# Last stage of a graph network kernel: the two biases by two products of 512 columns, from rows 0 and 1 and rows 32 and 33 of the array

## The chip, the cores and the metric

The kernel runs on one core of a Trainium2 chip. The metric is the device time of one execution in microseconds (us), taken as the median of several runs. TensorE (PE) multiplies, VectorE (DVE), ScalarE (ACT) and GpSimd (POOL) work on tiles, SyncE (SP) starts transfers.

## The reference

Two graph layers over 50,000 nodes of 256 features and 12,500 edges, each followed by a residual sum and a layer norm. Cut to what this change touches, the last layer is

```
h  = (x + aggr) @ W_g1.T + b_g1
hn = (h - mean(h)) * rsqrt(var(h) + eps) * ln_g + ln_b
z  = relu(hn) @ W_g2.T + b_g2
out = layernorm(x + z)
```

where `aggr` is the sum of the messages of the edges that end at a node. All of it is float32.

## The kernel before

The work is done in five stages, one after the other: `setup`, `edge0`, `edge1`, `dense1`, `edge2`, `dense2`, with all engines joined between them. The change touches `setup`, where the weights are prepared once, and `dense2`, the last stage.

`dense2` goes over 98 groups of 512 nodes (NG = 98, four blocks of 128 rows each, J = 4). Each engine runs a hand-written software pipeline (`pipelined`): a list of steps, each with a lag in groups. One turn of the list is called a group's period here. The loop body holds 8 turns; the first and the last turns are written out.

A float32 product is done in float32r parts: each operand is split into a high and a low part (`_hi`, `_lo`), and `product` adds hi by hi, hi by lo and lo by hi. With a contraction of 256 (KD = 2) that is 6 matmuls of 256 columns for one block of 128 rows.

The bias is added by a seventh matmul at the start of each block (line 1238). Its left operand `ones2` (called `two_rows` in the profile) is a 128x128 tile with ones in rows 0 and 1 and zeros below; its right operand `bias2[n]` (`u_bias`, `o_bias`) holds the high part of the bias in row 0, the low part in row 1 and zeros below. `u` is the product with W_g1 and `o` the one with W_g2.

TensorE's steps in one turn, in their order:

1. `o_rows(0)`: blocks 0 and 1 of `psO` (its first bank), 2 bias matmuls and 12 others
2. `turn_hn`: 8 transposes into `psN`
3. `o_rows(1)`: blocks 2 and 3 (second bank)
4. `u_rows(0)`: blocks 0 and 1 of `psU`
5. `turn_y`: 16 transposes into `psY`, of the rows of x and of the gathered rows
6. `u_rows(1)`: blocks 2 and 3

The waits that matter: `u_rows` waits for `y_hi` (ACT) and `y_lo` (DVE, line 1306), the parts of the turned input. Each half waits until the same half of the group before has been taken out of PSUM (`summed`: for `u` by ACT's `keep_u`, line 1290; for `o` by DVE's `total_o`, line 1319).

DVE's steps in one turn: `total_o(0)`, the statistics of `u`'s first half (L1330), `y_lo_` (L1306), the statistics of `u`'s second half, `total_o(1)`, four statistics of `o`, the two variances, `h_lo_` (L1312). ACT's: `norm("o")` (L1280, waits for POOL's `f_o_shift`), `y_hi_`, `keep_u(0)`, `keep_u(1)`, `norm("u")`, `h_hi_`, the store. POOL's: two powers (L1200) and four indirect gathers (L1190).

Of the kernel before, what the change touches and what calls it, by code (L numbers as in the profile page):

```python
# [5 lines left out]
F32R = mybir.dt.float32r  # L6
I32 = mybir.dt.int32
ALU = mybir.AluOpType
ACT = mybir.ActivationFunctionType

P = 128
D = 256
HID = 512
FE = 64
KD = D // P
# [18 lines left out]
class Signals:  # L34
# [6 lines left out]
    def sem(self, name):  # L41
        self.held.append(self.nc.alloc_semaphore(self.prefix + name))
        return self.held[-1]
# [12 lines left out]
def tools(nc, ctx, prefix, turn=4):  # L56


    TURN[0] = turn

    def sb(name, shape, dt=F32):
        return ctx.enter_context(nc.sbuf_tensor(prefix + name, shape, dt))

    def ring(n, name, shape, dt=F32):
        return [sb(f"{name}{u}", shape, dt) for u in range(n)] * (turn // n)

    def ps(name, width=512):
        return ctx.enter_context(nc.psum_tensor(prefix + name, [P, width], F32))

    return sb, ring, ps, Signals(nc, ctx, prefix)  # L70


def fl(ap):

    return ap.bitcast(F32)
# [30 lines left out]
def upto(k, u, back=0, per=1, part=None):  # L106


    part = per if part is None else part
    if isinstance(k, int):  # L110
        return max(per * (TURN[0] * k + u - back) + part, 0) if TURN[0] * k + u >= back else 0
    return per * TURN[0] * k + per * (u - back) + part
# [49 lines left out]
def build_program(nc, A, out):  # L162
    ctx = ExitStack()
    with ctx:
        def dram(name, shape, dt=F32):
            return nc.dram_tensor(name, shape, dt, kind="Internal").ap()

        def sb(name, shape, dt=F32):
            return ctx.enter_context(nc.sbuf_tensor(name, shape, dt))

        x1_tab = dram("x1_tab", (NPAD, D))
        xT_tab = dram("xT_tab", (D, EPAD))
        p1_tab = dram("p1_tab", (EPAD + 1, HID))
        q2_tab = dram("q2_tab", (EPAD + 1, D))
        agg_tab = dram("agg_tab", (EPAD + 1, D))
        slot_tab = dram("slot_tab", (NPAD, 1), I32)
        idx_tab = dram("idx_tab", (P, NT * 4), I32)
        pol_tab = dram("pol_tab", (NT, P))

        def split(ctx, shapes):  # L180

            return {n: tuple(ctx.enter_context(nc.sbuf_tensor(n + part, s, F32R)) for part in ("_hi", "_lo"))
                    for n, s in shapes.items()}

        W = split(ctx, {"w1r": (P, KD, HID), "w2r": (P, KH, D), "wg1": (P, KD, D), "wg2": (P, KD, D),
                        "wc": (P, KD, D), "we1": (FE + 1, 1, D), "bc": (FE + 1, 1, D)})
        cols = {n: sb(n + "_col", (P, KD)) for n in ("ln_g", "ln_b", "ble")}
        ident = sb("ident", (P, P))
        minus_half = sb("minus_half", (P, J))
        ones2 = sb("two_rows", (P, P), F32R)  # L190
        bias2 = {n: sb(n + "_bias", (P, D), F32R) for n in "uo"}

        with ExitStack() as edges:
            W |= split(edges, {"w1l": (P, KD, HID), "w2l": (P, KH, D)})
            B = {n: edges.enter_context(nc.sbuf_tensor(n + "_row", (P, w), F32)) for n, w in (("b1", HID), ("b2", D))}
            inv_deg = edges.enter_context(nc.sbuf_tensor("inv_deg", (P, NT), F32))
            setup(nc, A, W, B, ones2, bias2, cols, ident, minus_half, idx_tab, pol_tab, slot_tab, p1_tab, q2_tab,
                  agg_tab)
            edge0(nc, A, W, B, ident, idx_tab, inv_deg, slot_tab, xT_tab, p1_tab)
            edge1(nc, A, W, B, ident, idx_tab, inv_deg, slot_tab, xT_tab, p1_tab, q2_tab)  # L200
        dense1(nc, A, W, ident, minus_half, slot_tab, p1_tab, q2_tab, x1_tab)
        edge2(nc, A, W, cols, ident, idx_tab, pol_tab, x1_tab, agg_tab)
        dense2(nc, W, ones2, bias2, cols, ident, minus_half, slot_tab, x1_tab, agg_tab, out)


def setup(nc, A, W, B, ones2, bias2, cols, ident, minus_half, idx_tab, pol_tab, slot_tab, p1_tab, q2_tab,
# [6 lines left out]
    with ctx:  # L213
        sb, _, ps, S = tools(nc, ctx, "s_")
# [20 lines left out]
        bg = {n: sb(n + "_bg", (P, D)) for n in "uo"}  # L235
        bg_hi = sb("bg_hi", (P, D), F32R)
        bg_lo = sb("bg_lo", (P, D))
        no_slot = sb("no_slot", (P, NPAD // P), I32)
        ps_wc = ps("ps_wc", KD * D)
        ps_bc = ps("ps_bc")  # L240
# [65 lines left out]
        @block.vector  # L306
        def _(dve):
            count = [0]

            def done(ins):  # L310

                count[0] += 1
                ins.then_inc(step, 1)
                dve.wait_ge(step, count[0])

            dve.wait_ge(const, 8)
            dve.wait_ge(small_in, 16 * n_small[0])
            for k in range(KD):
                done(dve.tensor_scalar(be2_wide[:, k, :], zeros[:, 0:P], be2[:, k:k + 1], None, ALU.add))
            done(dve.tensor_scalar(pol_c[:], pol_in[:], 0.0, 1.0, ALU.max, ALU.min))  # L320
            dve.tensor_scalar(pol[:, 0:NT], pol_c[:], 0.01, None, ALU.add).then_inc(pol_ok, 1)
            dve.tensor_copy(idx_i[:, :, 0], src_in[:])
            dve.tensor_copy(idx_i[:, :, 1], dst_in[:])
            dve.tensor_copy(dst_f[:], dst_in[:])
            done(dve.tensor_copy(next_f[:], next_in[:]))
            done(dve.tensor_tensor(same[:], dst_f[:], next_f[:], ALU.is_equal))
            done(dve.scalar_tensor_tensor(out=scat_f[:], in0=same[:], scalar=float(SKIP),
                                          in1=dst_f[:], op0=ALU.mult, op1=ALU.add))
            dve.tensor_copy(idx_i[:, :, 2], scat_f[:]).then_inc(idx_ok, 1)
            dve.wait_ge(pol_turned, 1)  # L330
            dve.tensor_copy(pol_t[:], ps_pol[:, 0:P]).then_inc(pol_kept, 1)
            dve.wait_ge(w_in, 16 * n_w[0])
            for name in raw:
                if name == "bc":
                    dve.wait_ge(folded, 1)
                    done(dve.tensor_copy(raw["bc"][FE:FE + 1, 0, :], ps_bc[FE:FE + 1, 0:D]))
                hi, lo = W[name]
                done(dve.tensor_copy(hi[:], raw[name][:]))
                done(dve.tensor_tensor(lo[:], raw[name][:], fl(hi[:]), ALU.subtract))
            done(dve.tensor_tensor(ones2[:], ident[:, 0:1].to_broadcast((P, P)), ident[:, 1:2].to_broadcast((P, P)),  # L340
                                   ALU.add))
            for n in "uo":
                done(dve.tensor_copy(bg_hi[:], bg[n][:]))
                done(dve.tensor_tensor(bg_lo[:], bg[n][:], fl(bg_hi[:]), ALU.subtract))
                done(dve.tensor_scalar(bg_lo[:], bg_lo[:], ident[:, 1:2], None, ALU.mult))
                done(dve.scalar_tensor_tensor(out=bias2[n][:], in0=fl(bg_hi[:]), scalar=ident[:, 0:1], in1=bg_lo[:],
                                              op0=ALU.mult, op1=ALU.add))
            hi, lo = W["wc"]
            wc = ps_wc[:].rearrange("p (k n) -> p k n", k=KD)
            done(dve.tensor_copy(hi[:], wc))  # L350
            done(dve.tensor_tensor(lo[:], wc, fl(hi[:]), ALU.subtract))
# [776 lines left out]
def dense2(nc, W, ones2, bias2, cols, ident, minus_half, slot_tab, x1_tab, agg_tab, out):  # L1128

    ctx = ExitStack()  # L1130
    with ctx:
        sb, ring, ps, S = tools(nc, ctx, "f_", 8)
# [21 lines left out]
        row_ps, summed, moments, var_ok, rooted, rstd, normed = (  # L1154
            {n: sem(a + n) for n in "uo"} for a in ("row_ps", "summed", "moments", "var_ok", "rooted", "rstd", "normed"))
# [52 lines left out]
        def _(pe):  # L1208
# [22 lines left out]
            def rows_of(n, bank, left, hi, lo, weight):  # L1231
                def part(half):
                    def stage(k, u):
                        pe.wait_ge(hi, upto(k, u))
                        pe.wait_ge(lo, upto(k, u))
                        pe.wait_ge(summed[n], upto(k, u, 1, 2, half + 1))
                        for j in (2 * half, 2 * half + 1):
                            pe.matmul(bank[:, j * D:(j + 1) * D], ones2[:], bias2[n][:], start=True, stop=False)  # L1238
                            final = product(pe, bank[:, j * D:(j + 1) * D],
                                            lambda s, c: left[s][u][:, c, j * P:(j + 1) * P],  # L1240
                                            lambda s, c: W[weight][s][:, c, :], KD, fresh=False)
                        final.then_inc(row_ps[n], 1)
                    return stage
                return part
# [152 lines left out]
```

## Time and profile before

| | before |
|---|---|
| median of 3 runs | 3418.41 us (3417.52 to 3420.65) |
| the profiled execution | 3417.36 us |
| its span, first to last instruction | 3415.6 us |
| mean granted TensorE clock | 0.972 of full speed |
| TensorE busy over the span | 3064.1 us (90%), 22455 matmuls |
| `dense2`, first to last product | from 2428.5 us to the end, 3415.6 us |

A busy TensorE is not one at its peak: a matmul's recorded duration is longer than the distance between the starts of two that follow each other, so distances of starts are what the text reads. Where a row says "x2" or "x8", it holds so many instructions in a row.

### The profile page before, as it was taken

The numbers are of one execution on the slowest core, as the hardware profiler recorded it, in microseconds if no ns is written. First come the engines' busy times: TensorE is split into PE (matmuls) and PEld (weight loads), VectorE is DVE, ScalarE is ACT, GpSimd is POOL, SyncE is SP. The second block draws the span as 40 slices with busy tenths as digits, with TensorE's granted clock in tenths as the row PEclk, the third lists the DMA queues.
The fourth block names the chain that finished last, engine by engine and source line by source line (L and its number), as shares of the span: only waits on it lengthen the run. The fifth ranks groups of instructions, "written<-read, shape, count | busy, mean of one in ns | idle before, by whom it ended". The sixth has DMA issues, their size and how long they took to land. (4 is left out here: it accounts for less than half of the span.)

```text
span 3415.6 us, 71447 instructions
## 1 busy us (share of the span) xinstructions
PE 3064.1 (90%) x22455; PEld 2853.2 (84%) x22455; DVE 2183.8 (64%) x5287; ACT 1651.5 (48%) x2843; POOL 2451.1 (72%) x2364
## 2 busy tenths in 40 slices
PE   2767799979999999999999999688699999999997
PEld 2555799969888888888888888677699999999997
DVE  5787688845555555555555555466377777777776
ACT  0221233323333333333333333344488888888887
POOL 4775788668787878787787877344577777777774
PEclk7899899989999999999999999899899999999999
DMA  4777666567666666666666665455655555555553
GB/s 122 193 214 205 163 179 179 149 170 181 176 178 182 182 174 181 173 183 182 175 180 173 181 181 151 128 163 165 131 160 161 157 164 159 157 164 160 156 164 105
DMA packets 298988, 572.12 MB, mean 168 GB/s; under 512 B 94618, under 2 KB 172832, under 8 KB 298912
## 3 DMA queue, kind: packets, MB, share of 16 engines
q0 software_dynamic: 92512, 257.11, 33.0%
q1 hardware_dynamic: 124864, 147.06, 15.1%
q10 hardware_dynamic: 81536, 167.01, 13.4%
q8 instruction: 39, 0.64, 0.1%
q14 instruction: 37, 0.30, 0.0%
HBM read 403.50 MB, written 167.49 MB: 167 GB/s over the span
## 5 line engine op out<-in xcount | busy, mean ns | idle before, releaser
L801 POOL DMA_INDIRECT d_pg<-p_tab,d_slot x392 | 398.2, 1016 | 205.7 <-issue 147.1
L1190 POOL DMA_INDIRECT f_ag<-agg_tab,f_slot x392 | 398.6, 1017 | 168.7 <-issue 154.5
L810 POOL DMA_INDIRECT d_qg<-q_tab,d_slot x392 | 392.8, 1002 | 105.5 <-issue 105.2
L888 ACT ACTIVATE d_x<-d_zs,d_shift,d_rs 128x256 f32<-128x256 f32 x392 | 203.8, 591 | 497.8 <-POOL d_shift L825 497.8
L881 ACT ACTIVATE d_hT_hi<-d_psH 128x512 fp32r<-128x512 f32 x392 | 221.5, 589 | 441.3 <-PE d_psH L153 441.3
L903 DVE TENSOR_TENSOR d_xT_lo<-d_psT,d_xT_hi 128x1024 fp32r<-128x1024 f32 x98 | 120.0, 1225 | 431.7 <-ACT d_xT_hi L873 431.7
L150 PE MATMUL d_psZ<-w2r_hi,d_hT_hi 128*128 128x256 f32 x1568 | 393.8, 283 | 0.0
L151 PE MATMUL d_psZ<-w2r_lo,d_hT_hi 128*128 128x256 f32 x1568 | 393.6, 284 | 0.0
L150 PE MATMUL d_psH<-d_xT_hi,w1r_hi 128*128 128x512 f32 x784 | 344.2, 439 | 0.0
L910 DVE SCALAR_TENSOR_TENSOR d_hT_lo<-d_psH,d_hT_hi 128x512 fp32r<-128x512 f32 x392 | 259.2, 683 | 83.1 <-ACT d_hT_hi L881 82.8
L151 PE MATMUL d_psH<-d_xT_lo,w1r_hi 128*128 128x512 f32 x784 | 310.6, 396 | 0.0
L151 PEld LDWEIGHTS d_psZ<-w2r_lo,d_hT_hi 128*128 128x128 f32 x1568 | 297.3, 190 | 8.1
L150 PEld LDWEIGHTS d_psZ<-w2r_hi,d_hT_hi 128*128 128x128 f32 x1568 | 296.3, 189 | 7.5
L159 PE MATMUL d_psH<-ident,d_pg 128*128 128x128 f32 x1568 | 241.9, 277 | 55.7 <-DVE d_hT_lo L910 49.2
L159 PEld LDWEIGHTS d_psH<-ident,d_pg 128*128 128x128 f32 x1568 | 186.8, 142 | 100.5 <-DVE d_hT_lo L910 63.1
L1319 DVE TENSOR_TENSOR f_os<-f_psO,f_x 128x512 f32<-128x512 f32 x196 | 133.8, 683 | 189.6 <-PE f_psO L153 180.9
L153 PE MATMUL d_psZ<-w2r_hi,d_hT_lo 128*128 128x256 f32 x1568 | 252.3, 284 | 0.0
L1280 ACT ACTIVATE f_o<-f_os,f_o_shift,f_o_rs 128x256 f32<-128x256 f32 x392 | 203.9, 592 | 87.8 <-POOL f_o_shift L1202 87.7
L153 PE MATMUL d_psH<-d_xT_hi,w1r_lo 128*128 128x512 f32 x784 | 244.6, 394 | 0.0
L1200 POOL TENSOR_TENSOR f_u_rs<-f_u_ve,minus_half 128x4 f32<-128x4 f32 x98 | 179.8, 1835 | 87.2 <-DVE f_u_ve L1343 87.2
L818 POOL TENSOR_TENSOR d_xb<-d_qg,d_x 128x1024 f32<-128x1024 f32 x98 | 235.7, 2405 | 4.9 <-DVE d_zs L921 2.6
L921 DVE TENSOR_TENSOR d_zs<-d_psZ,d_xb 128x512 f32<-128x512 f32 x196 | 134.6, 687 | 156.5 <-PE d_psZ L153 152.6
(194 smaller groups left out, 9645.9 us busy)
## 6 DMA issues: line engine op xcount, KB each, us to landing
d_x<-in_x SPq DMA_DIRECT2D x98, 512.0 KB, 3.8
x_tab<-d_x ACTq DMA_DIRECT2D x98, 512.0 KB
f_x<-x_tab SPq DMA_DIRECT2D x98, 512.0 KB, 6.2
out_rows<-f_o ACTq DMA_DIRECT2D x98, 512.0 KB, 3.3
p_tab<-e_p ACTq DMA_DIRECT2D x49, 512.0 KB
e_line<-in_dst_line SPq DMA_DIRECT2D x144, 128.5 KB
xT_tab<-e_xT ACTq DMA_DIRECT2D x49, 256.0 KB, 4.5
e_x<-xT_tab SPq DMA_DIRECT2D x49, 256.0 KB
```

The lines of the kernel that those rows point to most:

```text
L150: pe.matmul(ps, left(0, k), right(0, k), start=(fresh and k == 0), stop=False, skip_group_check=skip)
L151: pe.matmul(ps, left(0, k), right(1, k), start=False, stop=False, skip_group_check=skip)
L153: final = pe.matmul(ps, left(1, k), right(0, k), start=False, stop=(k == n_k - 1), skip_group_check=skip)
L159: return pe.matmul(ps, tile, ident, start=fresh, stop=closed, is_transpose=True, skip_group_check=True)
L801: pool.indirect_dma_start(out=pg[u][:, j, :], out_offset=None, in_=p1_tab, in_offset=at(slot[u][:, j:j + 1]), bounds_check=bound, oob_is_e ...
L810: pool.indirect_dma_start(out=qg[u][:, j, :], out_offset=None, in_=q2_tab, in_offset=at(slot[u][:, j:j + 1]), bounds_check=bound, oob_is_e ...
L818: pool.tensor_tensor(xb[u][:], qg[u][:], x[u][:], ALU.add).then_inc(xb_ok, 1)
L881: act.activation(hT[0][u][:, m, :], psH[m % 2][:], ACT.Relu).then_inc(h_hi, 1)
L888: final = act.activation(x1[u][:, j, :], zs[u][:, j, :], ACT.Identity, bias=shift[u][:, j:j + 1], scale=rs[u][:, j:j + 1])
L910: dve.scalar_tensor_tensor(out=hT[1][u][:, m, :], in0=psH[m % 2][:], scalar=0.0, in1=fl(hT[0][u][:, m, :]), op0=ALU.max, op1=ALU.subtract) ...
L1190: pool.indirect_dma_start(out=ag[u][:, j, :], out_offset=None, in_=agg_tab, in_offset=at(slot[u][:, j:j + 1]), bounds_check=bound, oob_is_ ...
L1280: final = act.activation(result[u][:, j, :], total[u][:, j, :], ACT.Identity, bias=shift[u][:, j:j + 1], scale=rs[u][:, j:j + 1])
```

## The change

The two bias matmuls of a half, of 128 rows and 256 columns each, are replaced. The first half issues two matmuls of 2 rows and 512 columns for both banks (its own and the second half's), and the second half issues none. The first uses rows 0 and 1 of the array and fills bank 0, the second uses rows 32 and 33 and fills bank 1. For this `ones2` gets ones in rows 32 and 33 too, and `bias2[n]` holds the bias twice, 2 x 256 columns, in rows 0 and 1 and again in rows 32 and 33. The first half now waits until both halves of the group before have been taken out. The 12 other matmuls of a half stay.

```
-        bias2 = {n: sb(n + "_bias", (P, D), F32R) for n in "uo"}
+        bias2 = {n: sb(n + "_bias", (P, 2, D), F32R) for n in "uo"}
...
+        high, low = sb("high", (P, 1)), sb("low", (P, 1))
...
-            done(dve.tensor_tensor(ones2[:], ident[:, 0:1].to_broadcast((P, P)), ident[:, 1:2].to_broadcast((P, P)),
-                                   ALU.add))
+            done(dve.tensor_tensor(high[:], ident[:, 0:1], ident[:, 32:33], ALU.add))
+            done(dve.tensor_tensor(low[:], ident[:, 1:2], ident[:, 33:34], ALU.add))
+            done(dve.tensor_tensor(ones2[:], high[:].to_broadcast((P, P)), low[:].to_broadcast((P, P)), ALU.add))
...
-                done(dve.tensor_scalar(bg_lo[:], bg_lo[:], ident[:, 1:2], None, ALU.mult))
-                done(dve.scalar_tensor_tensor(out=bias2[n][:], in0=fl(bg_hi[:]), scalar=ident[:, 0:1], in1=bg_lo[:],
-                                              op0=ALU.mult, op1=ALU.add))
+                done(dve.tensor_scalar(bg_lo[:], bg_lo[:], low[:], None, ALU.mult))
+                for i in range(2):
+                    done(dve.scalar_tensor_tensor(out=bias2[n][:, i, :], in0=fl(bg_hi[:]), scalar=high[:], in1=bg_lo[:],
+                                                  op0=ALU.mult, op1=ALU.add))
...
-                        pe.wait_ge(summed[n], upto(k, u, 1, 2, half + 1))
+                        if half == 0:
+                            pe.wait_ge(summed[n], upto(k, u, 1, 2))
+                            for i in range(2):
+                                pe.matmul(bank[:, 2 * i * D:2 * (i + 1) * D], ones2[32 * i:32 * i + 2, :],
+                                          bias2[n][32 * i:32 * i + 2, :, :].rearrange("p i d -> p (i d)"),
+                                          start=True, stop=False, skip_group_check=True)
                         for j in (2 * half, 2 * half + 1):
-                            pe.matmul(bank[:, j * D:(j + 1) * D], ones2[:], bias2[n][:], start=True, stop=False)
                             final = product(pe, bank[:, j * D:(j + 1) * D],
                                             lambda s, c: left[s][u][:, c, j * P:(j + 1) * P],
-                                            lambda s, c: W[weight][s][:, c, :], KD, fresh=False)
+                                            lambda s, c: W[weight][s][:, c, :], KD, fresh=False, skip=True)
```

## Rows read from the trace of the kernel before

**Rows 1.** Stretches: busy us of PE, PEld, DVE, ACT, POOL; clock, DMA share, GB/s.
```profile
2500.00:2700.00 200.00, 194.49 (x1636) 190.66 (x1634) 153.24 (x494) 176.63 (x306) 151.42 (x165) 1.00 0.58 164
3100.00:3300.00 200.00, 193.81 (x1628) 189.83 (x1627) 151.85 (x483) 176.79 (x306) 149.91 (x162) 1.00 0.56 161
```

**Rows 2.** Waits from 2450 to 3370 us: total us, times, longest.
```profile
DVE f_os L1319 <- PE f_psO L153: 177.7, 90, 2.5
...
ACT f_o L1280 <- POOL f_o_shift L1202: 81.6, 86, 2.8
POOL f_u_rs L1200 <- DVE f_u_ve L1343: 70.1, 91, 6.2
PEld f_psU L1238 <- issue: 45.7, 94, 1.7
```

**Rows 3.** First and last of the 93 starts of `u_rows(0)` behind `o_rows(1)`.
```profile
2468.69 0.36 PE L1238 MATMUL f_psU<-u_bias,two_rows 128*128 128x256 f32 x1
...
3371.47 0.36 PE L1238 MATMUL f_psU<-u_bias,two_rows 128*128 128x256 f32 x1
```

**Rows 4.** TensorE from 2609 to 2615 us: start, us, line, tiles, count.
```profile
2609.66 0.28 PE L1238 MATMUL f_psO<-o_bias,two_rows 128*128 128x256 f32 x1
...
2611.33 1.04 PE L159 MATMUL f_psN<-ident,f_hn 128*128 128x128 f32 x8
2612.12 0.36 PE L1238 MATMUL f_psO<-o_bias,two_rows 128*128 128x256 f32 x1
2612.32 0.28 PE L150 MATMUL f_psO<-wg_hi,f_hT_hi 128*128 128x256 f32 x1
...
2613.63 0.40 PE L153 MATMUL f_psO<-wg_hi,f_hT_lo 128*128 128x256 f32 x2
2614.41 0.38 PE L1238 MATMUL f_psU<-u_bias,two_rows 128*128 128x256 f32 x1 [0.38 <-DVE f_yT_lo L1306]
2614.63 0.28 PE L150 MATMUL f_psU<-wg_hi,f_yT_hi 128*128 128x256 f32 x1
```

**Rows 5.** VectorE in the same stretch.
```profile
2611.60 0.69 DVE L1319 TENSOR_TENSOR f_os<-f_psO,f_x 128x512 f32<-128x512 f32 x1 [2.06 <-PE f_psO L153]
...
2612.86 1.21 DVE L1306 TENSOR_TENSOR f_yT_lo<-f_psY,f_yT_hi 128x1024 fp32r<-128x1024 f32 x1
```

**Rows 6.** TensorE's weight loads in the same stretch.
```profile
2612.09 0.19 PEld L1238 LDWEIGHTS f_psO<-o_bias,two_rows 128*128 128x128 f32 x1
2612.20 0.19 PEld L150 LDWEIGHTS f_psO<-wg_hi,f_hT_hi 128*128 128x128 f32 x1
2612.32 0.19 PEld L151 LDWEIGHTS f_psO<-wg_lo,f_hT_hi 128*128 128x128 f32 x1
```

**Rows 7.** TensorE in `dense1`: matmuls of 512 columns behind transposes.
```profile
1504.69 0.48 PE L150 MATMUL d_psH<-d_xT_hi,w1r_hi 128*128 128x512 f32 x1
1505.01 0.39 PE L151 MATMUL d_psH<-d_xT_lo,w1r_hi 128*128 128x512 f32 x1
1505.24 0.40 PE L150 MATMUL d_psH<-d_xT_hi,w1r_hi 128*128 128x512 f32 x1
```

**Rows 8.** A weight load of 65 rows in `edge2`.
```profile
2251.49 0.19 PEld L151 LDWEIGHTS e_ps_r<-e_rp_lo,we_hi 65*128 65x128 f32 x1
```

**Rows 9.** Who empties PSUM: ACT for `u`, VectorE for `o`'s second half.
```profile
2611.02 1.06 ACT L1290 ACTIVATE f_us<-f_psU 128x512 f32<-128x512 f32 x2
...
2604.83 0.68 DVE L1319 TENSOR_TENSOR f_os<-f_psO,f_x 128x512 f32<-128x512 f32 x1
```

**Rows 10.** The end of `setup` on VectorE, and one small operation of `dense2`.
```profile
34.96 0.48 DVE L346 SCALAR_TENSOR_TENSOR o_bias<-s_bg_hi,ident,s_bg_lo 128x256 fp32r<-128x256 f32 x1
35.48 0.69 DVE L350 CAST wc_hi<-s_ps_wc 128x512 fp32r<-128x512 f32 x1
36.20 0.69 DVE L351 TENSOR_TENSOR wc_lo<-s_ps_wc,wc_hi 128x512 fp32r<-128x512 f32 x1
37.92 0.36 SPq L405 DMA_DIRECT2D e_idx<-idx_tab  x1
...
2607.43 0.17 DVE L1342 TENSOR_SCALAR f_o_shift<-f_o_mv 128x4 f32<-128x4 f32 x1
```

## The prediction

> **What bounds the last stage now.** I read the profile's page, then the stage in stretches, then its waits, then one period instruction by instruction. In two stretches of 200 us, the second 600 us behind the first, TensorE is busy for 97% and its granted clock is 1.00, the level of 2.4 GHz [rows 1]. This looks like a stage bound by TensorE, in which each matmul saved is time saved. The waits say otherwise. In nearly every one of the 98 groups VectorE sits idle for some 2 us until TensorE has finished the first half of `o` (177.7 us, 90 times), and in nearly every group TensorE's next weight load sits idle before `u` (45.7 us, 94 times) [rows 2]. Two engines that wait for each other once per group form a loop, and its length is the period: (3371.47 - 2468.69) / 92 = 9.81 us in the mean [rows 3].
>
> The timeline shows this loop. TensorE finishes `o_rows(0)` and goes on to the transposes at 2611.33 [rows 4]. VectorE takes that half out at 2611.60, does two statistics, and ends `y_lo` at 2612.86 + 1.21 = 2614.07 [rows 5]. `u_rows(0)` starts at 2614.41 [rows 4]. So 3.08 us pass from the end of `o_rows(0)` to the start of `u_rows(0)`, all set by VectorE. TensorE's own work there is `turn_hn` and `o_rows(1)`, and its last two matmuls start at 2613.63 [rows 4]. By the distance of starts below they are through at 2613.63 + 2 x 0.12 = 2613.87. TensorE stands for 0.54 us here, and for 45.7 / 94 = 0.49 us in the mean by its loads [rows 2].
>
> Thus TensorE's work falls into two parts. `u_rows(0)`, `turn_y`, `u_rows(1)` and `o_rows(0)` are on the loop, us for us. `turn_hn` and `o_rows(1)` lie beside VectorE's chain, and what they lose only makes the stall longer.
>
> **The change part by part.** First the units, from distances of starts.
>
> - A matmul of 256 columns: from 2609.66 to 2611.33 are 14 of them, 0.119 us each [rows 4].
> - A matmul of 512 columns: 0.23 us (1505.01 to 1505.24) [rows 7].
> - A weight load that could not be made ahead: behind transposes the bias matmul takes 0.20 us instead of 0.12, and its load stands only 0.03 ahead of it, at 2612.09 [rows 4, 6]. Behind the stall it takes 0.22 us [rows 4], and a matmul of 512 columns behind transposes 0.32 instead of 0.23 [rows 7]. So it adds about 0.09 us.
> - Two loads follow each other at 0.11 us at best (2612.09 to 2612.20) [rows 6]. A load of 65 rows is recorded as long as one of 128, 0.19 us [rows 6, 8]. I expect the same of 2 rows.
>
> *Removed.* Six of the eight bias matmuls of a period lie on the loop. The two of `o_rows(1)` lie in TensorE's stall and give nothing. Of `u_rows(1)` both go: -0.24 us. The load that can't be made ahead behind `turn_y` stays, now for the first product.
>
> *Added.* A pair of 512 columns in `o_rows(0)` and one in `u_rows(0)`, both on the loop, as they stand in the first half. What a pair costs no row shows: no matmul of this kernel uses a part of the array's rows as a tile of its own. Its bounds from rows are these.
>
> - Lowest: both run at once and no load is felt, 0.23 us, as one matmul of 512 columns.
> - One after the other with every load ahead: 0.46 us.
> - Highest: one after the other, with loads that can't be made ahead where the use of the array changes (0.09 each way), and at each change an empty array. A matmul is recorded for 0.28 us while the next starts after 0.12 [rows 4], so an emptying costs 0.16 us more. That gives 0.46 + 2 x (0.09 + 0.16) = 0.96 us.
>
> I take a value between: the two matmuls overlap, since they use different rows and banks, but the second can't start before its load, 0.11 us behind the first. And the array's change of use costs what it costs from transposes to products, 0.09 us, on either side. This is the nearest change of mode that rows show. In `o_rows(0)` that is 0.09 + 0.11 + 0.23 + 0.09 = 0.52 us against 0.24 before: +0.28. In `u_rows(0)` the first load is late already because of the stall, before as after. Before, its two bias matmuls take 0.22 + 0.12 = 0.34 us, after the pair it is 0.10 + 0.11 + 0.23 + 0.09 = 0.53: +0.19.
>
> What a change between full products and tiles costs is also where a rule speaks against this change. The rows show 0.08 to 0.09 us from transposes to products [rows 4, 7]. The Trainium skill, "TensorEngine Tiling (Array Packing)", Key Properties, says that changing the tiling mode, not just the tile, drains TensorE. By the rows' 0.09 us the time comes out at my forecast, by a full emptying at 3489 us, the rival further down.
>
> *The wider wait.* `u_rows(0)` now waits for both copies of `u`. They start at 2611.02 and end at 2612.08, and `u_rows(0)` starts at 2614.41: 2.3 us to spare [rows 4, 9]. `o_rows(0)` waits for VectorE's second `total_o`, done at 2604.83 + 0.68 = 2605.51, and starts at 2609.66: 4.1 us to spare [rows 4, 9]. Both waits cost nothing. Would one be late, all of TensorE's queue behind it would stand, and VectorE's `total_o(0)` next. The second halves lose a wait that never held them. No DMA moves.
>
> *Setup.* VectorE ends `setup`: its last operation is through at 36.89 and the next stage's first load starts at 37.92 [rows 10]. What is added there counts. Two more products of 256 columns at 0.52 us (34.96 to 35.48), and two sums of one column each, bounded by an operation of four columns at 0.17 us, with the hand-over some 0.04 us more (34.96 + 0.48 to 35.48) [rows 10]: 1.04 + 2 x 0.2 = 1.4 us. Nothing hides it.
>
> *Sum.* Per group 0.28 + 0.19 - 0.24 = +0.23 us. Times 98 groups that is +22.5 us, with setup +24 us. The profiled execution took 3417.36 us, of which 1.76 us lie outside its span of 3415.6, and the median of the runs is 1.05 us above it. So 3417.36 + 24 + 1.05 = 3442 us.
>
> **Rivals.**
>
> *In series, without a price for the change of use.* Pair 0.46 us: (0.46 - 0.24) x 2 - 0.24 = +0.20 us, times 98 = 19.6, with setup +21 us: 3439 us. It speaks for it that 65-row products among 128-row ones pay nothing, and against it that nothing would then come of the different rows.
>
> *In series, with it.* (0.46 + 0.18 - 0.24) + (0.46 + 0.09 - 0.24) - 0.24 = +0.47 us, +47 us: 3466 us.
>
> *Emptying at each change.* My forecast plus 0.16 us at three places (into and out of `o`'s pair, out of `u`'s; going into `u`'s the array is empty anyway): 0.23 + 0.48 = +0.71 us, times 98 = 70, with setup +71 us: 3489 us. For it: the two uses of the array are a deeper change than transposes, whose products never waited for the 0.16. Against it: no row shows any such wait. This is the case that the page's drain would make.
>
> *Overlap, with every load made ahead.* Pair 0.11 + 0.23 = 0.34 us: 2 x 0.10 - 0.24 = -0.04 us, -4 us, and with setup -2.5 us: 3416 us, no difference. Loads run ahead in all steady products [rows 6], so it needs only that a change of use is free.
>
> *The other side: the pair costs one matmul.* If the second weight load is not felt, the pair is 0.23 us: 2 x (0.23 - 0.24) - 0.24 = -0.26 us, times 98 = -25.5, with setup -24 us: 3394 us. It turns faster as soon as a pair costs less than (2 x 0.24 + 0.24) / 2 = 0.36 us. Against it: loads stand 0.11 us apart at best and the products of 256 columns 0.12 [rows 4, 6], so the loads leave no free place into which a second one fits, and fewer rows don't shorten one [rows 8]. The gain would be kept: POOL has 70.1 / 91 = 0.77 us per group and ACT 81.6 / 86 = 0.95 to spare [rows 2]. The Trainium skill, "TensorE: Matmul & The Clock Gate", Part 3, has matmuls in different row groups start about 4 ns apart; that is this case.
>
> Were TensorE's work alone the bound, all eight bias matmuls would count, 0.95 us, against two pairs of 0.52: nearly nothing. The stall of 0.49 us in 94 groups excludes it.
>
> **Chances.** Forecast 0.33. In series free of a price 0.13, in series with it 0.09, emptying 0.13: slower in all 0.68. Overlap with loads ahead 0.16 (3416, within the bound). The pair as one matmul 0.16. A measurement of this kernel can tell about 0.2%, that is 6.8 us: faster 0.16, same 0.16, slower 0.68. The range reaches from below the case without difference, 3410, to the emptying one, 3490, and leaves out the fastest. My own case, by a pair's price 0.05 us either way (10 us), lies in 3432 to 3452.
>
> **What would show it.** In the changed profile: a pair's distance from its first start to the first product's (0.52 us in `o`, 0.53 in `u`), in it the second start 0.11 us behind the first or 0.23 and more, and the load of the first product with or without its lead. TensorE's stall before `u_rows(0)` grows by 0.24 us to about 0.75, as `o_rows(1)` gets shorter, and 3.08 us from `o_rows(0)` to `u_rows(0)` stay. The period rises from 9.81 by 0.23 to 10.04. If the period falls, the pair was below 0.36 us. If the 3.08 us change, my loop was read wrongly. A gap between `u_rows(1)` and `o`'s pair well above 0.09 us is the emptying.

## The result, and the profile after

| | before | after |
|---|---|---|
| median | 3417.97 us (4 runs, 3416.72 to 3420.65) | 3456.95 us (4 runs, 3453.19 to 3460.53) |
| ratio | 1 | 1.0112, 95% interval 1.0099 to 1.0125 |
| span of the profiled execution | 3415.6 us | 3451.1 us |

The change makes the kernel slower by 39 us in the median; its profiled execution is one of its quicker ones and 35.5 us longer in span. The forecast was 3442 us with a range of 3410 to 3490: the direction and the range hold, the size was 24 us and is 39.

The stretches of the last stage after the change, with the columns of [rows 1]:

```profile
2500.00:2700.00 200.00, 190.03 (x1497) 173.94 (x1497) 148.40 (x477) 171.69 (x297) 146.27 (x159) 1.00 0.58 158
3100.00:3300.00 200.00, 189.62 (x1496) 173.57 (x1495) 147.45 (x475) 170.52 (x296) 144.91 (x157) 1.00 0.57 156
```

Every engine is less busy than in [rows 1] at the same granted clock: the work is stretched, not raised. The waits from 2450 to 3400 us, to be read against [rows 2]:

```profile
DVE f_os L1326 <- PE f_psO L153: 212.1, 90, 3.1
...
POOL f_u_rs L1203 <- DVE f_u_ve L1350: 98.7, 90, 6.6
ACT f_o L1287 <- POOL f_o_shift L1205: 72.1, 87, 3.1
PEld f_psU L1242 <- issue: 67.5, 94, 1.6
...
PEld f_psU L150 <- issue: 22.9, 94, 0.2
PEld f_psO L150 <- issue: 22.5, 92, 0.3
```

VectorE waits 2.36 us a group for the first half of `o` instead of 1.97. The two last rows are new: TensorE's weight loads stand idle for 0.24 us in front of the load that follows each pair, in nearly every group. The stretch in which this happens, TensorE first (start, duration, line, tiles, count):

```profile
2605.97 0.40 PE L153 MATMUL f_psU<-wg_hi,f_yT_lo 128*128 128x256 f32 x2
2606.30 0.50 PE L1242 MATMUL f_psO<-o_bias,two_rows 2*128 2x512 f32 x2
2606.72 0.38 PE L150 MATMUL f_psO<-wg_hi,f_hT_hi 128*128 128x256 f32 x1
2606.95 0.28 PE L151 MATMUL f_psO<-wg_lo,f_hT_hi 128*128 128x256 f32 x1
...
2608.26 1.04 PE L159 MATMUL f_psN<-ident,f_hn 128*128 128x128 f32 x8
...
2610.32 0.40 PE L153 MATMUL f_psO<-wg_hi,f_hT_lo 128*128 128x256 f32 x2
2611.24 0.49 PE L1242 MATMUL f_psU<-u_bias,two_rows 2*128 2x512 f32 x2 [0.52 <-DVE f_yT_lo L1313]
2611.67 0.38 PE L150 MATMUL f_psU<-wg_hi,f_yT_hi 128*128 128x256 f32 x1
2611.89 0.28 PE L151 MATMUL f_psU<-wg_lo,f_yT_hi 128*128 128x256 f32 x1
```

and its weight loads:

```profile
2606.30 0.18 PEld L1242 LDWEIGHTS f_psO<-o_bias,two_rows 2*128 2x128 f32 x2
2606.72 0.19 PEld L150 LDWEIGHTS f_psO<-wg_hi,f_hT_hi 128*128 128x128 f32 x1 [0.24 <-issue]
2606.83 0.19 PEld L151 LDWEIGHTS f_psO<-wg_lo,f_hT_hi 128*128 128x128 f32 x1
```

The reader is to see two things. First, the pair is one row in both views: two loads together last 0.18 us, as long as one, and two matmuls together 0.50 us. Both loads and both products run at the same time; in the trace's own records, which this view joins, the second of either starts some 3 ns behind the first. Second, there is empty time on either side. The last product of `u` is through at 2605.97 + 0.24 = 2606.21, but the pair's loads begin at 2606.30. They hold the products back by 0.11 us (the distance of two loads in [rows 6]), and the 512 columns take 0.22 us (so much more does a second product of 512 columns cost in the run with the same rows below; the distance of starts in [rows 7] is 0.23). So the pair is fed in by 2606.63; yet the next load begins at 2606.72. And it takes 0.11 us in which nothing else is done, so that the second product stands at 2606.95.

From 2606.21 to 2606.83 (0.12 ahead of the second product) the pair in `o_rows(0)` takes 0.62 us: 0.09 empty + 0.11 load + 0.22 columns + 0.09 empty + 0.11 load. I call the 0.09 us the emptying of the array; the trace shows only that nothing is loaded or multiplied in them. In `u_rows(0)` it is 0.53 us from its start at 2611.24 to 2611.77, since the array is empty before it anyway. With 0.24 and 0.34 us before, and 0.24 saved in `u_rows(1)`, that is +0.38 + 0.19 - 0.24 = +0.33 us a group. The mean of 92 periods, between the starts of `turn_hn` of the third and the 95th group, went from 9.813 to 10.155 us: +0.342, or 31.4 us over these 92 periods alone. In the mean of the groups `o_rows(0)` got 0.30 us longer from its first start, `u_rows(0)` 0.20, and `u_rows(1)` with the gap behind it 0.15 shorter.

The loop is as it was. From the end of `o_rows(0)` (2608.26) to `u_rows(0)` (2611.24) it is 2.98 us. In most groups of before and after it is 2.91 or 2.98, and 2.97 in the mean of both kernels; the 3.08 us of the group in [rows 4] are an exception. VectorE's part of it:

```profile
2608.53 0.69 DVE L1326 TENSOR_TENSOR f_os<-f_psO,f_x 128x512 f32<-128x512 f32 x1 [2.40 <-PE f_psO L153]
...
2609.80 1.21 DVE L1313 TENSOR_TENSOR f_yT_lo<-f_psY,f_yT_hi 128x1024 fp32r<-128x1024 f32 x1
```

`setup` got 2.0 us longer, 1.4 were forecast. Its end, to be read against [rows 10], and ahead of it two rows each of before and after:

```profile
19.42 0.69 DVE L338 CAST w1r_hi<-s_w1r_raw 128x1024 fp32r<-128x1024 f32 x1 [12.25 <-DMA ble_col<-in_ble]
31.76 0.29 DVE L340 TENSOR_TENSOR two_rows<-ident 128x128 fp32r<-128x128 f32 x1
...
19.98 0.69 DVE L339 CAST w1r_hi<-s_w1r_raw 128x1024 fp32r<-128x1024 f32 x1 [12.68 <-DMA ble_col<-in_ble]
32.33 0.16 DVE L341 TENSOR_TENSOR s_high<-ident 128x1 f32<-128x1 f32 x1
...
36.44 1.00 DVE L349 SCALAR_TENSOR_TENSOR o_bias<-s_bg_hi,s_high,s_bg_lo 128x256 fp32r<-128x256 f32 x2
...
38.20 0.69 DVE L354 TENSOR_TENSOR wc_lo<-s_ps_wc,wc_hi 128x512 fp32r<-128x512 f32 x1
39.92 0.35 SPq L408 DMA_DIRECT2D e_idx<-idx_tab  x1
```

VectorE is 0.57 us behind before it comes to the first changed operation (31.76 against 32.33), as it waited longer for the first transfers (until 19.42 and 19.98; between 18.78 and 19.98 in the runs of this document). From there on the change costs (38.20 + 0.69 - 32.33) - (36.20 + 0.69 - 31.76) = 1.43 us.

### The profile page after: what moved, and what is told of

Its sections match the earlier page's. It is cut to its first block and busy times, and to the rows that moved or that the text cites. A ratio compares the mean times of both kernels' runs of the same rounds, so it can differ in the third digit from the quotient of the medians.

```text
span 3451.1 us, 70547 instructions
## 1 busy us (share of the span) xinstructions
PE 3078.3 (89%) x22063; PEld 2806.3 (81%) x22063; DVE 2181.8 (63%) x5291; ACT 1651.4 (48%) x2843; POOL 2450.8 (71%) x2364
## 3 DMA queue, kind: packets, MB, share of 16 engines
q10 hardware_dynamic: 81536, 167.01, 13.4%
```

## The experiments

Theory A is the reading above. Theory B is the forecast (the second product 0.11 us late, a change of use costs one late load). Theory C is that the two run in series, or that the 512 columns in the first half are what costs. Three of the runs leave biases out of the result, as their expectations say. The period is the mean over the same 92 groups as above; it is the sharper number, since the kernel before itself ran between 3413.9 and 3430.1 us beside these runs.

| run | median | ratio to before, 95% interval | period |
|---|---|---|---|
| before | | 1 | 9.813 |
| after | 3456.95 | 1.0112 (1.0099 to 1.0125) | 10.155 |
| full rows | 3441.86 | 1.0056 (1.0035 to 1.0078) | 10.020 |
| same rows | 3501.13 | 1.0230 (1.0208 to 1.0252) | 10.588 |
| one bank | 3461.86 | 1.0112 (1.0088 to 1.0135) | 10.154 |
| u ahead | 3394.77 | 0.9920 (0.9898 to 0.9941) | 9.577 |
| no bias in o_rows(1) | 3422.01 | 1.0002 (0.9992 to 1.0012) | 9.812 |
| no bias in u_rows(1) | 3405.83 | 0.9951 (0.9931 to 0.9970) | 9.662 |
| a tile for each | 3669.12 | 1.0722 (1.0703 to 1.0742) | 12.367 |
| u ahead, o split | 3397.87 | 0.9928 (0.9909 to 0.9946) | 9.615 |
| wide wait | 3421.92 | 1.0011 (1.0002 to 1.0021) | 9.821 |
| u by tiles ahead | 3402.00 | 0.9956 (0.9939 to 0.9973) | 9.632 |
| ScalarE's order | 3446.94 | 1.0086 (1.0069 to 1.0103) | 10.118 |

### Full rows in place of small tiles

```
-                                pe.matmul(bank[:, 2 * i * D:2 * (i + 1) * D], ones2[32 * i:32 * i + 2, :],
-                                          bias2[n][32 * i:32 * i + 2, :, :].rearrange("p i d -> p (i d)"),
+                                pe.matmul(bank[:, 2 * i * D:2 * (i + 1) * D], ones2[:],
+                                          bias2[n][:].rearrange("p i d -> p (i d)"),
```

(with ones in rows 0 and 1 alone)

> The changed kernel, but both bias products of 512 columns use all 128 rows (ones in rows 0 and 1 only), so the array is never used in parts. Theory A, read from the profile after: the two small products run fully at once, and each change between full products and tiles costs about 0.09 us of emptying and an unhidden load of 0.11. Then a full-rows pair is 0.46 us with its loads ahead, a period is 9.81 + 0.22 + 0.22 - 0.24 = 10.01 us, and the time about 3417.5 + 20 + 2 = 3439 us, between before and after. Theory B, as forecast (second product 0.11 us behind the first for its load, a change costs 0.09 us once): the same here. Theory C: the cost is the 512 columns in the first half, not the tiles: then as the changed kernel, 3453 to 3457 us.

Measured 3441.86 us and a period of 10.02 us, where 10.01 was expected: as theories A and B have it. That the 512 columns in the first half are the cost is out: it would have given the changed kernel's time.

```profile
2600.33 0.62 PE L1242 MATMUL f_psO<-o_bias,two_rows 128*128 128x512 f32 x2
2600.79 0.28 PE L150 MATMUL f_psO<-wg_hi,f_hT_hi 128*128 128x256 f32 x1
2600.91 0.28 PE L151 MATMUL f_psO<-wg_lo,f_hT_hi 128*128 128x256 f32 x1
```

The pair takes 0.46 us, and the second product behind it stands 0.12 us after the first: its load was made ahead. In `o_rows(0)` two products of full rows in series cost less than two small ones at once, 0.46 against 0.62 us. In `u_rows(0)`, where the array is empty before the pair, the two ways differ by 0.02 us, the other way round.

### Both small products from the same rows

```
-                                pe.matmul(bank[:, 2 * i * D:2 * (i + 1) * D], ones2[32 * i:32 * i + 2, :],
-                                          bias2[n][32 * i:32 * i + 2, :, :].rearrange("p i d -> p (i d)"),
+                                pe.matmul(bank[:, 2 * i * D:2 * (i + 1) * D], ones2[0:2, :],
+                                          bias2[n][0:2, :, :].rearrange("p i d -> p (i d)"),
```

> The changed kernel, but both small products come from rows 0 and 1, so that they can't run at once. Theory A (fully at once in the changed kernel): each pair gets longer by a whole product of 512 columns less what its load hides, 0.21 to 0.23 us, two pairs a group on the loop: +41 to +45 us over the changed kernel, about 3497 us. Theory B (second starts 0.11 us late): +0.12 us a pair, +24 us, about 3478 us. Theory C (in series already): no difference to the changed kernel.

Measured 3501.13 us; the period is 10.588, 0.433 above the changed kernel, 0.22 us a pair. TensorE in this run:

```profile
2600.75 0.73 PE L1242 MATMUL f_psO<-o_bias,two_rows 2*128 2x512 f32 x2
2601.41 0.39 PE L150 MATMUL f_psO<-wg_hi,f_hT_hi 128*128 128x256 f32 x1
```

and its loads:

```profile
2600.75 0.29 PEld L1242 LDWEIGHTS f_psO<-o_bias,two_rows 2*128 2x128 f32 x2
```

The two loads now take 0.29 us together instead of 0.18, and from the pair's start to the first product it is 0.66 us instead of 0.42. This is a whole product of 512 columns more, as theory A has it; B had 0.12, C nothing. Between two small products from the same rows no emptying is seen: it comes with the change from full rows to the small tile and back.

### One small product alone

```
-                            for i in range(2):
+                            for i in range(1):
...
-                                            lambda s, c: W[weight][s][:, c, :], KD, fresh=False, skip=True)
+                                            lambda s, c: W[weight][s][:, c, :], KD, fresh=half == 1, skip=True)
```

> The changed kernel without the second small product (rows 32 and 33, bank 1): the bias is left out of blocks 2 and 3 of both products. Theory A (both at once): a pair costs what one costs, so the same as the changed kernel within 5 us, 3450 to 3458 us. Theory B (second 0.11 us late): 0.11 us less per pair, -22 us, about 3433 us. Theory C (in series): -0.22 us per pair, -43 us, about 3412 us.

The ratio is 1.0112, that of the changed kernel, and the period 10.154 against 10.155 us. One of its periods is 12.7 us where the changed kernel has 11.1; without it the two differ by 0.02 us a group.

```profile
2603.08 0.49 PE L1242 MATMUL f_psU<-u_bias,two_rows 2*128 2x512 f32 x1 [0.45 <-DVE f_yT_lo L1313]
2603.51 0.39 PE L150 MATMUL f_psU<-wg_hi,f_yT_hi 128*128 128x256 f32 x1
```

One product takes the 0.43 us that two take (in the mean of the groups 0.01 us less). The second is free to within 0.02 us, where theory B had 0.11. The median of 3461.86 us must be compared by the ratio, as the kernel before was at 3421.73 beside it.

### A small tile for each bias matmul

```
-                            pe.matmul(bank[:, j * D:(j + 1) * D], ones2[:], bias2[n][:], start=True, stop=False)
+                            pe.matmul(bank[:, j * D:(j + 1) * D], ones2[0:2, :], bias2[n][0:2, :], start=True, stop=False)
```

(the kernel before, with eight visits to the small tile in a group)

> The kernel before, with each of its eight bias matmuls of 256 columns taken from rows 0 and 1 alone, at its old place: eight visits to the small tile in a group in place of two in the changed kernel. By the price read from the profile after (0.09 us of emptying and 0.11 of load going in, 0.10 and 0.11 coming out, 0.11 of columns, together 0.51 to 0.53 against 0.12) a visit costs 0.39 us more where the load was ahead before and 0.2 to 0.3 where it was late: six on the loop +2.1 us, the two in o_rows(1) fill the stall and add about 0.25: +2.3 us a group, +227 us, about 3645 us. If a change of use costs only the late load of 0.09 us each way (as forecast): about 0.18 a visit, +0.9 us a group, 3510 us. If it costs nothing: same as before.

Measured 3669.12 us, period 12.367: +2.55 us a group, where theory A had +2.3 and B +0.9.

```profile
2607.76 0.38 PE L1238 MATMUL f_psO<-o_bias,two_rows 2*128 2x256 f32 x1
2608.07 0.39 PE L150 MATMUL f_psO<-wg_hi,f_hT_hi 128*128 128x256 f32 x1
2608.30 0.28 PE L151 MATMUL f_psO<-wg_lo,f_hT_hi 128*128 128x256 f32 x1
...
2608.98 0.38 PE L1238 MATMUL f_psO<-o_bias,two_rows 2*128 2x256 f32 x1
```

A block takes 2608.98 - 2607.76 = 1.22 us, against 0.83 before (7 x 0.119), so a visit costs 0.39 us more than a full product of the same columns. My +2.3 was too small since I had counted 0.2 to 0.3 us for a visit behind transposes; there it costs the 0.39 us too. Eight visits are 8 x 0.39 = 3.1 us. The period grew by 2.55 us, as they first use up TensorE's stall of some 0.49 us in front of `u_rows(0)`. The 0.07 us left are not explained.

### What lies on the loop: one half without its biases

```
-                            pe.matmul(bank[:, j * D:(j + 1) * D], ones2[:], bias2[n][:], start=True, stop=False)
+                            bare = n == "o" and half == 1
+                            if not bare:
+                                pe.matmul(bank[:, j * D:(j + 1) * D], ones2[:], bias2[n][:], start=True, stop=False)
...
-                                            lambda s, c: W[weight][s][:, c, :], KD, fresh=False)
+                                            lambda s, c: W[weight][s][:, c, :], KD, fresh=bare)
```

> The kernel before, without the two bias matmuls of o_rows(1): the bias is left out of blocks 2 and 3 of the last product. The reading of the loop (those two lie in TensorE's stall beside VectorE's chain): same as before within 3 us, and the stall before u_rows(0) longer by 0.24 us. Rival (TensorE's work sets the period): 98 x 0.24 = 23 us less, 3395 us.

Ratio 1.0002, period 9.812 against 9.813 us. The wait of TensorE's load in front of `u_rows(0)`:

```profile
PEld f_psU L1240 <- issue: 66.9, 94, 2.0
```

It is 66.9 us here against 45.7 in [rows 2], 0.23 us a group more: the two matmuls that went are this wait now. For the second half of `u`, with the other lines as above, it is different:

```
+                            bare = n == "u" and half == 1
```

> The kernel before, without the two bias matmuls of u_rows(1): the bias is left out of blocks 2 and 3 of the first product. The reading of the loop (they are on it): 98 x 0.24 = 23 us less than before, about 3395 us. Rival (any two bias matmuls are worth the same, because TensorE's work sets the period): the same 23 us here as in the run without the biases of o_rows(1). Rival (neither counts, VectorE's or POOL's work sets it): same as before.

Ratio 0.9951, about -17 us (-10 to -24), period 9.662, where -23 us were expected. That there is a gain here and none in the other half is as the loop has it. Most groups lost the whole 0.24 us (9.82 to 9.58, 9.76 to 9.52). Most of what is missing lies in three groups: in this run the 25th, 51st and 77th period take 12.1, 13.5 and 13.7 us, where before they took 11.0, 10.8 and 11.1, 6 to 7 us more together. Just ahead of each of them GpSimd stands before a gather. Here is the first of them before the change:

```profile
2670.18 1.08 POOL L1190 DMA_INDIRECT f_ag<-agg_tab,f_slot  x1 [0.67 <-issue]
2673.26 1.00 POOL L1190 DMA_INDIRECT f_ag<-agg_tab,f_slot  x1 [2.00 <-issue]
2674.56 1.00 POOL L1190 DMA_INDIRECT f_ag<-agg_tab,f_slot  x1 [0.30 <-issue]
```

The gap of 2.00 us instead of 0.30 is there in every run at the same three groups. The period behind it is 2.5 to 4.1 us longer than the others in this run, 1 to 1.3 before, and no longer at all in the run with a tile for each (12.37 us, as all of its periods). That the gap makes these periods long is read from where it stands; what it comes from, and why its 1.7 us can cost 4, wasn't tried.

### The wait for both halves alone

```
-                        pe.wait_ge(summed[n], upto(k, u, 1, 2, half + 1))
+                        if half == 0:
+                            pe.wait_ge(summed[n], upto(k, u, 1, 2))
```

> The kernel before, with only the waits of the change: the first half waits until both halves of the group before are out of PSUM, the second half has no such wait. The reading of the profile (2.3 and 4.1 us to spare): same as before within 3 us. Rival (the wait is late in some groups): some us slower, with a stall in front of u_rows(0) that ends with ScalarE's copy.

The ratio is 1.0011 (1.0002 to 1.0021), some 4 us in the medians with 0.7 to 7 us possible. The period is 9.821 against 9.813, 0.8 us in the stage. So a small cost is there, and its size is at the edge of what can be told. In three of the eight groups of a loop turn the period is 9.86 in place of 9.82. No wait in front of `u_rows(0)` that ends with ScalarE's copy appeared.

### u's biases ahead of the waits

```
-                        pe.wait_ge(hi, upto(k, u))
-                        pe.wait_ge(lo, upto(k, u))
+                        if n == "o":
+                            pe.wait_ge(hi, upto(k, u))
+                            pe.wait_ge(lo, upto(k, u))
                         if half == 0:
                             pe.wait_ge(summed[n], upto(k, u, 1, 2))
...
+                        if n == "u":
+                            pe.wait_ge(hi, upto(k, u))
+                            pe.wait_ge(lo, upto(k, u))
```

(in the kernel of full rows; the bias doesn't depend on y, so it can be multiplied while VectorE is still at `y_lo`)

> The kernel of full rows and 512 columns, but u's two bias products are issued ahead of the waits for y's high and low parts, into the stall in front of u_rows(0). The reading of the loop says: u's biases leave the loop (-0.24 us in the first half, the late load stays; -0.24 us in the second), o keeps 0.46 in its first half, +0.22, so a period of 9.81 - 0.48 + 0.22 = 9.55 us at the earliest, if the stall of 0.37 to 0.44 us holds the pair's 0.46: 3417.5 - 25 + 2 = 3394 us; with the stall overfilled by up to 0.1 us, 3404. If TensorE's work alone set the time: no difference to the full-rows kernel, 3439 us.

Measured 3394.77 us, ratio 0.9920: the lowest median of all versions.

```profile
2601.54 0.63 PE L1243 MATMUL f_psU<-u_bias,two_rows 128*128 128x512 f32 x2
2602.14 0.36 PE L150 MATMUL f_psU<-wg_hi,f_yT_hi 128*128 128x256 f32 x1
2602.33 0.28 PE L151 MATMUL f_psU<-wg_lo,f_yT_hi 128*128 128x256 f32 x1
```

The pair follows the last product of `o` without a gap, and only 0.14 us pass between its end (2601.54 + 0.46) and the first product: the stall is used. The mean period is 9.577 us, with 9.55 expected. The median is 9.47, against 9.76 before; three long periods (13.5, 11.9 and 13.4 us at the places named above) raise the mean.

Then, in that kernel, `o`'s biases by one product of 512 columns in each half:

```
+                        banks = (half,) if n == "o" else (0, 1) if half == 0 else ()
+                        if banks:
+                            pe.wait_ge(summed[n], upto(k, u, 1, 2, banks[-1] + 1))
+                            for i in banks:
...
```

> u's two bias products of 512 columns and full rows ahead of the waits for y, as in the run that gave 3394.8 us, and o's biases by one product of 512 columns in each half, for its own bank. The reading of the loop: o_rows(0) gets 0.23 us shorter, but TensorE's stall is then full: its work alone is 48 x 0.119 + 4 x 0.23 + transposes 2.54 and late loads 0.16, 9.33 us a group, against 9.46 in the middle of that run. So 0.13 to 0.2 us a group less, about 3378 to 3382 us. If the loop still held alone: 0.23 less, 3372 us.

Measured 3397.87 us: no gain over the run before it, and neither of the two expected times. The periods swing between 9.25 and 9.7 us, and eight of the 92, six of them at the same place of the loop's 8 turns, take 10.7 to 10.8. From 2700 to 2900 us of this run:

```profile
DVE f_os L1331 <- PE f_psO L153: 27.1, 19, 1.5
ACT f_o L1292 <- POOL f_o_shift L1205: 19.7, 19, 2.3
...
DVE f_os L1331 <- ACT f_o L1292: 4.6, 2, 2.3
DVE f_u_st L1342 <- ACT f_us L1302: 4.4, 11, 0.7
```

In 11 of 21 groups VectorE's statistics of `u` now wait for ScalarE's copies. The two waits of 2.3 us for ScalarE's `norm(o)` (`f_o`) fall into the two periods of 10.7 us in this stretch, and there ScalarE itself had waited 2.3 us for GpSimd's shift. By these waits another chain, from GpSimd through ScalarE, has become the longest. I tried to shorten it by ScalarE's order:

```
-            pipelined(act, NG, [(norm("o", os_, o), 7), (y_hi_, 0), (keep_u(0), 1), (keep_u(1), 1),
-                               (norm("u", us, hn), 2), (h_hi_, 3), (store, 7)])
+            pipelined(act, NG, [(y_hi_, 0), (keep_u(0), 1), (keep_u(1), 1), (norm("o", os_, o), 7),
+                               (norm("u", us, hn), 2), (h_hi_, 3), (store, 7)])
```

> As the run with u's biases ahead and o's split (3397.9 us), but ScalarE takes norm(o), which waits for GpSimd, behind y_hi and the two copies of u. In that run VectorE's first statistics of u waited for ScalarE's copies and the period swung between 9.26 and 9.5 us and more. If that chain (GpSimd's shift, norm(o), y_hi, the copies of u, VectorE) was what kept the run from its 3380 us: now 9.3 us a group, 3378 to 3384 us. If GpSimd's own work is the bound: no difference.

Measured 3446.94 us, 49 us slower than the run it starts from. Neither expectation holds. Its waits from 2450 to 3350 us:

```profile
DVE f_os L1331 <- ACT f_o L1292: 202.8, 86, 2.4
...
ACT f_yT_hi L1268 <- PE f_psY L159: 131.9, 89, 1.6
```

`norm(o)` now comes after ScalarE's wait for TensorE's transposes (131.9 us), and VectorE, which may not overwrite `os` before it, waits 202.8 us. So this run says only that the order can't be turned so. That the chain through ScalarE holds the run before is read from its waits and not shown by an experiment.

Last, again from the run with `o` split, `u`'s pair ahead, but by small tiles (`u`'s bias tile gets its second copy in rows 32 and 33 again):

```
+                                rows = slice(32 * i, 32 * i + 2) if n == "u" else slice(0, P)
+                                pe.matmul(bank[:, 2 * i * D:2 * (i + 1) * D], ones2[rows, :],
+                                          bias2[n][rows, :, :].rearrange("p i d -> p (i d)"),
```

> As the run with u's biases ahead and o's split (3397.9 us), but u's pair comes from rows 0 and 1 and rows 32 and 33. It stands behind o_rows(1), where the stall is already full. Theory A: the pair costs 0.62 us there instead of 0.46 and the late load of the first product is lost too in part: +0.16 us a group, up to +16 us, 3414 us; less where ScalarE's chain, not TensorE, sets the period: at least +5 us. If the small tiles pay off as soon as they stand beside VectorE's chain: the same or faster than 3398 us.

Measured 3402.00 us, ratio 0.9956 against 0.9928, with intervals that overlap. The period is 9.632 against 9.615, less than 2 us in the stage. At least 5 us were expected. By the periods it is less, by the two ratios 10 us, so the run doesn't decide. The tiles gained nothing beside VectorE's chain.

## Why the prediction was right, and where it wasn't

*The number.* The time lies in the range, but the range of 3410 to 3490 took in every rival but the fastest, so this says little. Of my own case, 3432 to 3452 us, it lies 5 us outside. What can be judged is the sum, term by term.

*What bounds the stage: right.* Without the two biases of `o_rows(1)` the time stays and the stall grows by 0.23 us. Without the two of `u_rows(1)` it falls by 17 us. From `o_rows(0)` to `u_rows(0)` it is 2.97 us in the mean, before and after. The stall before `u_rows(0)`, 0.54 us in the group shown before, is 2611.24 - 2610.56 = 0.68 us here; in the mean of the loads' waits it went from 45.7 / 94 to 67.5 / 94 us, +0.23, as forecast with 0.24.

*What is removed: right*, -0.24 us on the loop.

*The pair in `u_rows(0)`: the sum right, 0.53 us, its parts wrong.* I let the second product start 0.11 us late for its load. Both loads and both products run at once: 0.42 us to the first product's load with two products and with one, 0.66 when both use the same rows. That saved 0.11 us, and an empty 0.09 us behind the pair took it back. That the sum came out is luck.

*The pair in `o_rows(0)`: this is the term that was mis-sized*, +0.28 forecast and +0.38 measured, 0.52 against 0.62 us. I took the change of use to cost what the change from transposes to products costs, 0.09 us each way, which is a load not made ahead. A change of use costs that load and the emptying of the array: 0.09 + 0.11 us going in, 0.09 + 0.11 coming out. The forecast had the emptying as a rival, and that rival was right in kind: it priced an emptying at 0.16 us, and it is 0.09. The result lies between the two, 0.342 us a group, where they had 0.23 and 0.71, also since the second product is not late. The sign that the forecast named for the emptying, a gap well above 0.09 us in front of `o`'s pair, would not have shown it: the gap is 0.09 us, and the load's 0.11 comes behind it, inside the pair's own record.

The Trainium skill, "TensorEngine Tiling (Array Packing)", Key Properties, says that a change of tiling mode drains TensorE: the trace agrees, with an empty 0.09 us on either side. The Trainium skill, "TensorE: Matmul & The Clock Gate", Part 3, has matmuls in different row groups start about 4 ns apart: the trace agrees, with some 3 ns between the starts of a pair, and one bank's product alone gives a period of 10.154 us and both 10.155. I had used the second only for the rival on the faster side, and there the first was left out. Put together they give 0.09 + 0.11 + 0.22 + 0.09 + 0.11 = 0.62 us.

*The wider wait: nearly right.* It was put at nothing and costs 0.8 us in the stage by the periods, up to 7 by the ratio.

*Setup: right.* The change costs 1.43 us there, with 1.4 forecast. The other 0.57 of the 2.0 us are there before the first changed operation and come with the first transfers.

*The rest.* 0.342 - 0.23 = 0.11 us a group is 11 us of the 15 us missed, and the later start in `setup` is 0.6. The profiled execution is 35.5 us longer in span, the median 39: the other executions of the changed kernel spread over 7 us. I can't tell more of these 3.5 us.

*The rivals.* In series is out: the same rows cost 0.22 us more per pair. Loads made ahead is out: the load behind each pair stands idle for 0.24 us first. The pair as cheap as one matmul of 512 columns is right for the products and wrong for the price, as the array's change of use is 0.4 us on its own; 0.36 us for a pair was the point from which it would have been faster. No run tells whether this price belongs to the small tile as such or to every product of so few rows, as all runs with 2 rows use the small tile.

## What to carry to other kernels

Two small products in different rows of the array do run at once here, but the way into this use of the array and out of it costs 0.4 us, more than a full product of 512 columns (0.23 us). So a visit with products of 512 columns (0.62 us) pays only if it replaces more full products than that. In front of `u_rows(0)`, where the array is empty anyway, it cost as much as the two full products in series, 0.02 us aside; a place where it gains wasn't found. And before saving TensorE's work, find the loop it lies on: here two bias matmuls were worth 17 us in one half and nothing in another, and moving `u`'s biases into the stall gave 27 us over the kernel before, with as many columns multiplied.

## What was not expected of the hardware

Two products of 2 rows and 512 columns in different row groups take as long as one, to within 0.02 us (0.43 us from the start to the next product, periods of 10.155 and 10.154 us), their weight loads too (0.18 us for two). In the same row group the loads take 0.29 us and the pair 0.22 us more. A visit of 256 columns to a small tile costs 0.39 us above a full product. A gap of 2.00 us before one of GpSimd's gathers comes once in 26 groups (three times in the stage), and the period behind it is 1 us longer in the kernel before and up to 4 us longer when the period is 9.5 us; the cause is open.
